# Ternary feed-forward of the second layer: 32-bit operand split into three bfloat16 parts

### What is the reference?

```python
def ternary_quant(w_fp32, g=64):
    w = w_fp32.astype(jnp.bfloat16)
    w_g = w.reshape(-1, g)
    scale = jnp.clip(jnp.mean(jnp.abs(w_g), axis=-1, keepdims=True), 1e-08, None)
    q = jnp.clip(jnp.round(w_g / scale), -1, 1)
    w_hat = (q * scale).reshape(w.shape)
    return w + jax.lax.stop_gradient(w_hat - w)

# x: LayerNorm of the tokens, 1024 x 256
gu = jnp.einsum('bsd,hd->bsh', x, ternary_quant(w_gate_up))    # 256 -> 2048
gate, up = jnp.split(gu, 2, axis=-1)
h = jax.nn.silu(gate) * up                                     # 1024 wide
inv = jax.lax.rsqrt(jnp.mean(h * h, axis=-1, keepdims=True) + eps)
out = jnp.einsum('bsh,dh->bsd', h * inv, ternary_quant(w_proj))
```

### Which lines change?

The quantised weights stay in bfloat16: GpSimd writes them into `q16`, a view of the first half of each row of `qw`, and ScalarE's widening is gone. The transposed tokens are split into three bfloat16 parts, `x16` (ScalarE casts the first, GpSimd makes the other two), and `hid` into `h16` (ScalarE, VectorE, ScalarE, GpSimd in turn). Each product becomes three bfloat16 products, summed in PSUM. The fold comes two steps after its `make` instead of one; Silu waits for the gate half alone; the second sum of squares is issued before the last fold.

```diff
     wg = q16[:, 0:8].rearrange("p c (k g f) -> p c k g f", k=KC, g=2)
     wd = q16[:, 8:12].rearrange("p c (e o) -> p c e o", o=D)
+        x16 = F.tab[:].rearrange(...).bitcast(BF16).rearrange("p (a k t) -> p a k t", a=PARTS, k=KC)
+        h16 = F.M[:].rearrange(...).bitcast(BF16)[:, 0:3 * PARTS * BANK].rearrange("p (s a x) -> p s a x", s=3, a=PARTS)
...
                 def make(s):
                     if c == 0:
-                        pe.wait_ge(XT_ready, HALF * (h + 1))
-                    need(pe, gated, s)
+                        pe.wait_ge(x_split, HALF * (h + 1))
                     for g in range(2):
+                        need(pe, (silued, gated)[g], s)
                         for k in range(KC):
-                            mm = nc.tensor.matmul(g_ps[:, g, :], wg[:, c, k, g, :], XT[:, k, h * BANK:(h + 1) * BANK], start=k == 0, stop=k == KC - 1)
-                    mm.then_inc(made, 1)
+                            for part in range(PARTS):
+                                mm = nc.tensor.matmul(g_ps[:, g, :], wg[:, c, k, g, :], x16[:, part, k, h * BANK:(h + 1) * BANK],
+                                                      start=k == 0 and part == 0, stop=k == KC - 1 and part == PARTS - 1)
+                        mm.then_inc((gate_made, up_made)[g], 1)
 
                 def fold(s):
-                    pe.wait_ge(gated, s + 1)
+                    pe.wait_ge(h_split, s + 1)
                     for t in range(HALF):
-                        mm = nc.tensor.matmul(o_ps[h][:, t, :], hid[:, s % 2, t * P:(t + 1) * P], wd[:, c, :], ...)
+                        for part in range(PARTS):
+                            mm = nc.tensor.matmul(o_ps[h][:, t, :], h16[:, s % 3, part, t * P:(t + 1) * P], wd[:, c // 2, c % 2, :], ...)
                     mm.then_inc(folded, 1)
 
                 def feed(s):
                     if s < STEPS:
                         make(s)
-                    if 0 < s <= STEPS:
-                        fold(s - 1)
+                    if LAG <= s < STEPS + LAG:
+                        fold(s - LAG)
                     if s == FC + 1:
                         sum_squares(0)
+                    if s == STEPS:
+                        sum_squares(1)
...
             def _(act):
+                def high(s):
+                    act.wait_ge(gated, s + 1)
+                    need(act, folded, s - 2)
+                    nc.scalar.copy(h16[:, s % 3, 0, :], hid[:, s % 2, :]).then_inc(h_high, 1)
+
+                def middle(s):
+                    act.wait_ge(h_rest, s + 1)
+                    nc.scalar.copy(h16[:, s % 3, 1, :], rest[:, s % 2, :]).then_inc(h_middle, 1)
+
+                def feed(s):
+                    silu(s)
+                    high(s)
+                    square(s)
+                    middle(s)
...
-                        nc.scalar.copy(XT[:, :, t * P:(t + 1) * P], x_ps[:, 0:D].rearrange("p (c x) -> p c x", c=KC)).then_inc(XT_ready, 1)
+                        turned = x_ps[:, 0:D].rearrange("p (c x) -> p c x", c=KC)
+                        nc.scalar.copy(x16[:, 0, :, t * P:(t + 1) * P], turned).then_inc(x_high, 1)
+                        nc.scalar.copy(XT[:, :, t * P:(t + 1) * P], turned).then_inc(XT_ready, 1)
...
             def _(pool):
+                def split_x(t):
+                    ...
+                    link(nc.gpsimd.tensor_tensor(x_rest[:], XT[:, :, at], x16[:, 0, :, at], ALU.subtract))
+                    link(nc.gpsimd.tensor_copy(x16[:, 1, :, at], x_rest[:]))
+                    nc.gpsimd.tensor_tensor(x16[:, 2, :, at], x_rest[:], x16[:, 1, :, at], ALU.subtract).then_inc(x_split, 1)
+
+                def low(s):
+                    pool.wait_ge(h_middle, s + 1)
+                    nc.gpsimd.tensor_tensor(h16[:, s % 3, 2, :], rest[:, s % 2, :], h16[:, s % 3, 1, :], ALU.subtract).then_inc(h_split, 1)
...
             def _(dve):
                 def gate(s):
                     dve.wait_ge(silued, s + 1)
-                    need(dve, folded, s - 1)
+                    dve.wait_ge(up_made, s + 1)
+                    need(dve, h_rest, s - 1)
+                def take_rest(s):
+                    dve.wait_ge(h_high, s + 1)
+                    need(dve, h_split, s - 1)
+                    nc.vector.tensor_tensor(rest[:, s % 2, :], hid[:, s % 2, :], h16[:, s % 3, 0, :], ALU.subtract).then_inc(h_rest, 1)
...
 def roped_scores(...):
-                def widen(k):
-                    act.wait_ge(quantised, k + 1)
-                    nc.scalar.copy(qw[:, k, :], res[:]).then_inc(widened, 1)
...
-                    if k:
-                        pool.wait_ge(widened, k)
-                    nc.gpsimd.tensor_tensor(res[:], b, step[:], ALU.subtract).then_inc(quantised, 1)
+                    nc.gpsimd.tensor_tensor(q16[:, k, :], b, step[:], ALU.subtract).then_inc(quantised, 1)
...
+                q16 = qw[:].bitcast(BF16)[:, :, 0:BANK]
```

More of the change, by code:

```diff
@@ L1079, in latent_layer, with attend_and_feed @@
         G.pair_loads += HP // 4
-def attend_and_feed(nc, G, SC, PV, XT, qw, ready):
+def attend_and_feed(nc, G, SC, F, XT, q16, ready):
     FC, STEPS, HALF = 8, 16, NT // 2
@@ L1087, in attend_and_feed @@
     SLOTS = NT + 4
-    wg = qw[:, 0:8].rearrange("p c (k g f) -> p c k g f", k=KC, g=2)
-    wd = qw[:, 8:12].rearrange("p c x -> p (c x)").rearrange("p (c o) -> p c o", o=D)
+    PARTS, LAG = 3, 2
+    wg = q16[:, 0:8].rearrange("p c (k g f) -> p c k g f", k=KC, g=2)
+    wd = q16[:, 8:12].rearrange("p c (e o) -> p c e o", o=D)
     with Mem(nc, "af1") as u:
@@ L1094, in attend_and_feed @@
         small = u.sb("small", [P, NT, 9])
+        x16 = F.tab[:].rearrange("p c k t -> p (c k t)").bitcast(BF16).rearrange("p (a k t) -> p a k t", a=PARTS, k=KC)
+        x_rest = u.sb("x_rest", [P, KC, P])
+        h16 = F.M[:].rearrange("p g k u x -> p (g k u x)").bitcast(BF16)[:, 0:3 * PARTS * BANK].rearrange("p (s a x) -> p s a x", s=3, a=PARTS)
+        rest = u.sb("rest", [P, 2, BANK])
         sg = u.sb("sg", [P, BANK])
@@ L1109, in attend_and_feed @@
             u.sem(n) for n in names)
-        names = ("made", "silued", "gated", "squared", "sqd", "folded", "cleared", "rms_made", "rms_scaled", "rms_raised", "fed")
-        made, silued, gated, squared, sqd, folded, cleared, rms_made, rms_scaled, rms_raised, fed = (u.sem(n) for n in names)
+        names = ("gate_made", "up_made", "silued", "gated", "squared", "sqd", "folded", "cleared", "rms_made", "rms_scaled", "rms_raised", "fed")
+        gate_made, up_made, silued, gated, squared, sqd, folded, cleared, rms_made, rms_scaled, rms_raised, fed = (u.sem(n) for n in names)
+        names = ("x_high", "x_split", "h_high", "h_rest", "h_middle", "h_split")
+        x_high, x_split, h_high, h_rest, h_middle, h_split = (u.sem(n) for n in names)
         def live(t):
@@ L1139, in attend @@
                     for j in range(HP):
-                        mm = nc.tensor.matmul(a_ps[:, 0:D], pT[:, t % 2, j, :], PV[:, t // 2, j, :], start=j == 0, stop=j == HP - 1)
+                        mm = nc.tensor.matmul(a_ps[:, 0:D], pT[:, t % 2, j, :], F.PV[:, t // 2, j, :], start=j == 0, stop=j == HP - 1)
                     mm.then_inc(attended, 1)
@@ L1165, in fold @@
                     for t in range(HALF):
-                        mm = nc.tensor.matmul(o_ps[h][:, t, :], hid[:, s % 2, t * P:(t + 1) * P], wd[:, c, :],
-                                              start=c == 0 and t % 2 == 0, stop=c == FC - 1, skip_group_check=True)
+                        for part in range(PARTS):
+                            mm = nc.tensor.matmul(o_ps[h][:, t, :], h16[:, s % 3, part, t * P:(t + 1) * P], wd[:, c // 2, c % 2, :],
+                                                  start=c == 0 and t % 2 == 0 and part == 0, stop=c == FC - 1 and part == PARTS - 1,
+                                                  skip_group_check=True)
                     mm.then_inc(folded, 1)
@@ L1194, in _ @@
                         feed(step_of(j))
-                for s in range(step_of(SLOTS), STEPS + 1):
+                for s in range(step_of(SLOTS), STEPS + LAG):
                     feed(s)
-                sum_squares(1)
             @block.scalar
@@ L1202, in silu @@
                 def silu(s):
-                    act.wait_ge(made, s + 1)
+                    act.wait_ge(gate_made, s + 1)
                     need(act, gated, s)
                     nc.scalar.activation(sg[:], g_ps[:, 0, :], ACT.Silu).then_inc(silued, 1)
+                def high(s):
[5 more added lines that the diff above has]
+                    nc.scalar.copy(h16[:, s % 3, 1, :], rest[:, s % 2, :]).then_inc(h_middle, 1)
                 def square(s):
@@ L1223, in _ @@
                         act.wait_ge(x_turned, t + 1)
-                        nc.scalar.copy(XT[:, :, t * P:(t + 1) * P], x_ps[:, 0:D].rearrange("p (c x) -> p c x", c=KC)).then_inc(XT_ready, 1)
+                        turned = x_ps[:, 0:D].rearrange("p (c x) -> p c x", c=KC)
```

(41 more changed lines are left out.)

### What did one profiled run look like?

The page is one execution under the profiler, slowest core; times in us unless marked ns, Lnnn a source line. Parts: engine busy times, 40 slices in busy tenths (PEclk is TensorE's granted clock), DMA queues, the critical chain, the costliest instruction groups (busy, mean ns, idle before and its releaser), DMA issues. The chain is left out here.

```text
span 1165.7 us, 16034 instructions
## 1 busy us (share of the span) xinstructions
PE 937.8 (80%) x5306; PEld 590.0 (51%) x5306; DVE 597.4 (51%) x1292; ACT 347.3 (30%) x762; POOL 338.1 (29%) x410
## 2 busy tenths in 40 slices
PE   4799886999995889978998989956999857999600
PEld 2555433566553765655566544424567535666400
DVE  3877413667687712333774211122685663666633
ACT  2355451323422322212332312211333233444300
POOL 1145541212142410010142240021032115555276
PEclk9999997999997999987999989986999898999855
DMA  7000006110001000016000966835200683555343
GB/s 276 1 2 1 1 0 211 40 58 15 1 1 35 29 1 1 1 41 204 1 1 0 409 250 249 287 130 166 64 1 1 251 379 116 165 165 165 120 121 113
DMA packets 40496, 118.57 MB, mean 102 GB/s; under 512 B 7648, under 2 KB 25888, under 8 KB 37856
## 3 DMA queue, kind: packets, MB, share of 16 engines
q1 hardware_dynamic: 29024, 76.90, 18.6%
q0 software_dynamic: 7104, 19.41, 5.7%
q10 hardware_dynamic: 4288, 21.25, 4.6%
HBM read 102.32 MB, written 15.20 MB: 101 GB/s over the span
## 5 line engine op out<-in xcount | busy, mean ns | idle before, releaser
L1853 POOL DMA_INDIRECT g_pairs<-xd,moe_tok x80 | 76.4, 955 | 91.5 <-DVE moe_tok L2224 40.1
L1497 PE MATMUL fold_q_ps<-L1q_XT,L1q_M 128*128 128x512 f32 x192 | 94.1, 619 | 6.2 <-PEq L61 6.2
L1615 DVE TENSOR_TENSOR g_pairs<-fold_q_ps,L1q_tab 128x512 f32<-128x512 f32 x96 | 59.5, 683 | 31.1 <-PE fold_q_ps L1497 31.1
L1990 PE MATMUL moe_ps<-f_wb,moe_hT 128*64 x256 | 65.1, 384 | 6.8 <-ACT moe_hT L2103 5.2
L289 PE MATMUL L_u_ps<-L_wffn,L_fT 128*128 128x512 f32 x128 | 60.8, 610 | 0.0
L1157 PE MATMUL af_ps<-L1q_XT,L1q_qw 128*128 128x512 f32 x128 | 57.6, 593 | 0.0
L1497 PEld LDWEIGHTS fold_q_ps<-L1q_XT,L1q_M 128*128 128x128 f32 x192 | 35.4, 195 | 39.3 <-issue 38.9
L1859 POOL DMA_INDIRECT L3w_xn<-ys,moe_slot x48 | 45.5, 948 | 31.9 <-DMA ys<-g_pairs 17.5
L1261 DVE TENSOR_TENSOR af_hid<-af_sg,af_ps 128x512 f32<-128x512 f32 x16 | 11.0, 688 | 76.2 <-ACT af_sg L1205 76.2
L1656 POOL TENSOR_TENSOR fold_step<-fold_minus_q,fold_sc 128x512 bf16<-128x512 bf16 x12 | 13.9, 1155 | 121.7 <-DVE fold_minus_q L1637 121.7
L982 POOL TENSOR_TENSOR lat_E<-lat_E,lat_total 128x1024 f32<-128x1024 f32 x14 | 26.7, 1909 | 73.4 <-DVE lat_total L1022 73.4
(11 more groups left out here) (384 smaller groups left out, 2266.9 us busy)
## 6 DMA issues: line engine op xcount, KB each, us to landing
moe_wa_second<-in_L_wa SPq DMA_DIRECT2D x12, 1024.0 KB, 4.9
ys<-g_pairs SPq DMA_DIRECT2D x80, 128.0 KB
g_pairs<-in_L_wa SPq DMA_DIRECT2D x8, 768.0 KB, 6.9
lat_more<-in_L_wa SPq DMA_DIRECT2D x8, 768.0 KB, 6.6
L2w_XT<-in_L_wb SPq DMA_DIRECT2D x12, 512.0 KB, 5.5
f_wb<-in_L_wb ACTq DMA_DIRECT2D x1, 4096.0 KB, 37.6
fold_wa<-in_L_wa SPq DMA_DIRECT2D x3, 896.0 KB, 4.7
L_wffn<-in_L_w ACTq DMA_DIRECT2D x1, 2048.0 KB, 11.0
```

Source lines behind the costliest of these rows:

```text
L1497: mm = nc.tensor.matmul(q_ps[:, n % 2, x, :], F.M[:, g % 2, ic, x, c * P:(c + 1) * P], XT[:, ic, half * BANK:(half + 1) * BANK], start=ic ...
L1615: return nc.vector.tensor_tensor(dst.rearrange("p (b t) -> p b t", b=2), q_ps[:, p, x, :].rearrange("p (b t) -> p b t", b=2), F.tab[:, c, ...
L1853: nc.gpsimd.indirect_dma_start(out=x[:, n % R, :], out_offset=None, in_=xd, in_offset=bass.IndirectOffsetOnAxis(ap=tok[:, n:n + 1], axis=0 ...
L1990: nc.tensor.matmul(y_ps[0:SUB, n % 2, 0:D], hT[:, n % 2, c, 0:SUB], wb[:, bass.ds(experts[n], 1), c, :].rearrange("p e o -> p (e o)"), sta ...
```

### How fast was the old version?

| | before |
|---|---|
| median of 3 runs | 1147.66 us |
| the profiled execution, its span | 1165.7 us |
| TensorE busy | 937.8 us (80%) |
| VectorE busy | 597.4 us (51%) |
| ScalarE busy | 347.3 us (30%) |
| GpSimd busy | 338.1 us (29%) |
| the program of `attend_and_feed`, in the trace | about 374 to 516 us |
| TensorE busy from 411 to 449 us | 33.65 of 38.00 us |
| TensorE busy from 449 to 490 us | 41.00 of 41.00 us |

### What happened to the run time?

New time over old: 0.9879, so faster.

The changed kernel took 1131.07 us (median of 4 runs, 1126.63 to 1137.63) against 1147.13 us for the kernel before (4 runs, 1144.47 to 1147.79; the fourth came with the result): ratio 0.9879, 95% interval 0.9853 to 0.9906, so 10.8 to 16.9 us faster. Beside the later experiments it took 1128.88 us (4 runs) against 1145.88 us (7 runs), ratio 0.9856 (0.9811 to 0.9902).

A forecast was written before the change was run, and what follows sets the result against it. The prediction took TensorE as the limit where the change acts: 21 us saved over 16 steps, less 4 given back, plus 3 from the scores stage, made 20 us, hence 1128 us, range 1121 to 1137.

The forecast's parts named there:

- A step: One gate/up and fold step with three bfloat16 products: 3.85 us on TensorE, 1.32 less than the 5.17 before.
- the loop of gate, cast, residue, cast and Silu: Splitting of hid within a feed-forward step: about 3.2 us plus handovers, just under 3.85, so TensorE stays the limit.
- Given back: First five steps, woven with attention: casts delay copies and norms TensorE waits for, split of x delays step one; 4 us.
- The saved pass: Gate, up and fold products on TensorE: three parts cost 0.64 us instead of 0.86, saving 21 us over 16 steps.
- The splits: Casts and split of x in the first five steps, woven with attention: estimated to cost 4 us.
- The tail ends even: End of the feed-forward part: the sum of squares now hides, but the last split shows; no net change.
- The widening: Scores stage: ScalarE loses 12 widenings that GpSimd waited 24 us for; 3 us gained of TensorE's 6.0 us wait.
- The strongest way to the other side: Feed-forward steps: splitting chain in series with TensorE, 5.8 us per step, about 10 us slower, 1158 us; slower given 0.05.

### Why was the prediction right, and where its sum was off?

The forecast was 1128 us, 20 us faster, in a range of 1121 to 1137. Measured were 1131.07 us, 16.1 us faster by the medians (10.8 to 16.9 by the interval), and 17.0 us faster in a second group of runs. The direction and the main cause were right, the sum about 3 to 4 us too large.

The main cause of the measured outcome is one TensorE pass in four. TensorE had no idle time in the feed-forward steps; a 32-bit product of 512 columns occupies it for 0.86 us (two records, 0.43 apart), the three bfloat16 products that replace it for 3 x 0.216 = 0.65. With a fourth bfloat16 product added to every sum and nothing else changed, the step went from 3.90 back to 5.20 us (5.17 in 32 bits), the part with attention and feed-forward from 127.2 to 145.6 us (141.9 before), and the kernel took 1147.69 us against 1145.84 before: the whole gain was gone. "True FP32: 4 passes through PE array", states the Trainium skill, FP8 and Floating Point Precision, section TensorE Precision Notes; the 5.20 beside the 5.17 us agree with it. The Trainium skill, TensorE: Matmul & The Clock Gate, section Back-to-back issue gap, gives 216 ns for 512 columns and 109 for 256 at full clock by its formula for single matmuls; the 0.216 and 0.109 us of this trace agree. For a stream of weight loads and matmuls the same section gives about 131 ns at 512 columns; this is such a stream, and its 0.216 us do not bear that out.

Point by point:

- A step was forecast at 3.85 us from the difference of two latencies (593 and 377 ns). It took 3.90. The eleven steps that follow the attention gave 14.0 us, forecast 14.5. Right.
- That the splitting work stays behind TensorE there: the loop of gate, cast, residue, cast and Silu was forecast at 3.2 us plus handovers. The trace shows 3.21, and with the third product left out TensorE waited for it, with steps of about 3.2 us instead of the 2.6 of its own work. Right; the margin is only 0.7 us.
- "Given back: in the first five steps ..., I estimate 4 us." This is the term that missed in size; no row stood behind the 4. Forecast were 6.6 us gained in five steps less 4, so 2.6 us; all that lies outside the eleven steps gave 0.7 us (14.7 less 14.0). The mechanism was there: TensorE's waits for the normalised tile rose from 2.1 to 6.1 us. What was not in the sum is the granted clock: a group of attention matmuls took 5.15 us at 0.70 instead of 3.72 at 1.00. In a second trace of the same kernel, with the same waits, that group took 3.72 us; the part was 125.2 us, 16.7 less than before, which leaves 2.7 us outside the eleven steps, the 2.6 of the forecast. So the net term came out in one execution and not in the other, and what decides the clock is open. With the splitting operations queued one slot later in these steps, the waits were 2.2 us, the group took 3.72 us, the part 122.6 us and the kernel 1124.63 us: their place in the in-order queues, ahead of the norm and the copy that TensorE waits for, was the cause of the waits.
- That the sum came near is partly luck: three of its terms were off and partly cancelled. The saved pass was forecast at 21 us over 16 steps. Going from four products to three gave 18.4: in the steps woven with the attention TensorE's waits for the normalised tile took part of the saving back (4.9 us with four products, 6.1 with three), and behind the last `make` 1.3 us were gained where the saved products add up to about 2.2. The new schedule was given nothing: by itself, in 32 bits, it took 1141.12 us against 1145.84, and 4.1 us less in this part (137.8). The splits were put at 4 us: from that kernel to the one with the splits and four products the part grew by 7.9 us (137.8 to 145.6). 4.1 - 7.9 + 18.4 is the 14.7 us (141.9 to 127.2, by hundredths), where 0 - 4 + 21 had been forecast. About 1.7 of the 4.1 and 3.2 of the 7.9 us are attention groups at another clock: one of two ran slow before, none with the schedule alone, both with the splits.
- "The tail ends even": from the last `make` to the last addition it went from 10.8 to 10.1 us, though it now holds one more fold. Nearly right.
- The widening: 3 us forecast. The stage of the scores is 2.5 us shorter, and with the twelve casts put back it was 2.4 to 2.7 us longer again (194.4 us against 192.0 and 191.7). Nearly right.
- The sum of the parts is 14.7 + 2.5 = 17.2 us in the first pair of traces. The medians of the whole gave 16.1 and, in the second group of runs, 17.0 us; the time behind the changed part varied from 624.3 to 634.8 us between seven traces without an order that follows the changes, so the remaining 1 us is not resolved.
- The strongest way to the other side, a step with the split in series (5.8 us), did not come: two steps of lag, 7.8 us, cover the split of about 4.

### What carries over to other kernels?

Where one operand is exact in bfloat16 and TensorE is the limit, an exact split of the 32-bit operand saves one pass in four, about a quarter of the matmul time, and puts the splitting on the other engines; price each product by the spacing of the records, and check that the loop of the splitting engines is shorter than the new step. Where the split shares in-order queues with work that TensorE waits for directly, put it behind that work and let a longer lag absorb it; here this was worth at least as much (2.6 us) as the widening that the change removed (2.4 to 2.7). And run a change's schedule without its arithmetic: part of the gain can be had from it alone.

### What did the runs show of the hardware?

- Stretches of short waits can cost twice. The same sixteen records of attention took 3.7 us at a granted clock of 1.00 and 5.15 to 5.41 us at 0.67 to 0.70. The waits alone do not settle it: in the kernel with two products TensorE also waited 1.68 us twice, and both groups took 3.7 us; two traces of the same changed kernel, with the same waits, differed in one of the two. So a single trace of such a stretch is uncertain by about 1.5 us.
- With four bfloat16 products both groups ran slow (5.24 and 5.41 us); the part was 3.7 us longer than in 32 bits, where one was slow, and about 1.5 us of that are this.
